# Register values of sixteen jobs per load instead of eight, loaded on TensorE ahead of the wait for rows

## What was changed

`LOADS` goes from 8 to 16. The tables are unchanged; a load starts at jobs 0, 16, 32 ... of a sort and at job 157, where the tail jobs begin, so both engines, which use the same two helpers, fetch up to 16 values at a time. On TensorE the load is taken out of `sum_job` into `job_slots`, which is called before the wait for the rows of a beat; VectorE's place for its load stays as it was.

```diff
-LOADS = 8
+LOADS = 16
...
-            def sum_job(g, p):
-                n = NTH[g, p]
+            def job_slots(g, p):
                 if load_starts(p):
                     _, values = nc.values_load_multi_w_load_instructions(
                         slot_all[0:1, load_of(g, p)], [mybir.EngineType.PE], min_val=0, max_val=(RING - 1) * D,
                         skip_runtime_bounds_check_because="a number below 64 times 256")
                     slots.update(((g, p + i), v) for i, v in enumerate(values))
+
+            def sum_job(g, p):
+                n = NTH[g, p]
                 slot = slots.pop((g, p))
                 bank_of, deep = job_bank(n)
...
                         if p == 0:
                             pe.wait_ge(s_off, g + 1)
+                        job_slots(g_, p)
                         if p < TILES and p % TB == 0:
                             beat = beat_of(g, p)
                             pe.wait_ge(s_g[beat % SLOTS], rows_landed(beat))
                         sum_job(g_, p)
...
                     for t in tails_of(n):
+                        job_slots(SORTS - 1, TILES + t)
                         sum_job(SORTS - 1, TILES + t)
```

## The computation

```python
# layer 0: rows of edge_attr are added up by their edge's source node
agg = jnp.zeros_like(x).at[src].add(edge_attr)
h = relu(concat([x, agg, attention(x, u)]) @ W1.T + b1) ; x = x + h @ W2.T + b2
# layer 1: rows of the node table, gathered by source, are added up by destination
ht = relu(h @ W1 + b1) ; msg = sigmoid(w * ht[src] + b_param)
fsum = segment_sum(msg, dst, num_segments=6250)
c = (log(s / (1 - s)) - b_param) / w            # s = clip(fsum)
out = relu(normalise(concat([ht, c]) @ Wn + bn)) ; x = h + out
```

## Where the time went without the edit

| | |
|---|---|
| time before, median of 3 | 2474.07 us (2472.96 to 2475.93) |
| the profiled execution's own time | 2469.86 us |
| its span | 2468.1 us, 35853 instructions |
| TensorE busy | 2023.8 us (82%), granted clock 0.915 of full |
| VectorE busy | 1891.4 us (77%) |
| ScalarE busy | 1412.7 us (57%) |
| GpSimd busy | 1621.9 us (66%) |

### One profiled run, no edit

How to read it: one execution, slowest core, us unless ns; L and a number is a source line. 1 busy time by engine, 2 the same in 40 slices (tenths; PEclk the granted TensorE clock), 3 DMA queues, 4 the chain that set the end, 5 groups by cost and what they waited for, 6 DMA issues and landing times.

```text
span 2468.1 us, 35853 instructions
## 1 busy us (share of the span) xinstructions
PE 2023.8 (82%) x8987; PEld 1408.4 (57%) x8987; DVE 1891.4 (77%) x4857; ACT 1412.7 (57%) x4944; POOL 1621.9 (66%) x1656
## 2 busy tenths in 40 slices
PE   5778888889889889877986777986987887798885
PEld 3355566566556556645875555654654555575564
DVE  7867768978978987896776777798698788763377
ACT  5554466557458547655347444854664564485476
POOL 0077777777777777772027777777777777777703
PEclk6588899999989999999998888999998999899998
DMA  5043434444444444342547343443343343345438
GB/s 157 5 117 109 116 113 123 118 120 114 118 119 115 117 120 119 108 120 58 157 141 255 103 118 103 115 120 99 115 120 101 112 115 109 108 134 147 140 89 151
DMA packets 143877, 292.20 MB, mean 118 GB/s; under 512 B 31227, under 2 KB 73963, under 8 KB 143659
## 3 DMA queue, kind: packets, MB, share of 16 engines
q0 software_dynamic: 80800, 211.13, 31.2%
q1 hardware_dynamic: 61211, 76.68, 9.8%
q10 hardware_dynamic: 1668, 2.11, 0.3%
HBM read 250.46 MB, written 39.33 MB: 117 GB/s over the span
## 4 chain that ended last, share of the span: by engine, by line
PE 42%; DVE 26%; issue 11%; DMA 8%; POOL 7%; ACT 3%; DVEq 2%; SPq 1%; ACTq 0%; POOLq 0%
PE bank L1393 41%; DVE agg L1193 13%; POOL store L631 7%; DMA store<-g_table,idx_all 3%; DVE hits L1122 3%; DMA store<-in_edge_attr,idx_all 3%; DVE oh L1126 2%; DVE store L1126 2%; DVEq L1185 1%; DVE oh L1118 1%; DVE hit L1118 1%; DVE cum L1079 1%; DMA w1bT<-turned_scratch 1%; DVE store L1330 1%; ACT oh L822 1%
## 5 line engine op out<-in xcount | busy, mean ns | idle before, releaser
L1393 PE MATMUL bank<-store,oh 128*128 (+1 forms) x4900 | 1319.9, 403 | 313.7 <-DVE agg L1193 107.7
L1393 PEld LDWEIGHTS bank<-store,oh 128*128 128x128 f32 (+1 forms) x4900 | 832.6, 186 | 677.2 <-issue 358.4
L1193 DVE TENSOR_TENSOR agg<-bank,agg 128x256 f32 x2050 | 863.2, 421 | 385.8 <-PE bank L1393 288.6
L631 POOL DMA_INDIRECT store<-in_edge_attr,idx_all x785 | 776.9, 990 | 354.1 <-issue 149.9
L631 POOL DMA_INDIRECT store<-g_table,idx_all x785 | 768.0, 978 | 242.5 <-issue 154.4
L822 ACT ACTIVATE oh<-dist 128x128 f32<-128x128 f32 x2050 | 527.7, 301 | 457.2 <-PE bank L1393 433.3
L814 ACT ACTIVATE dist<-iota,nloc_all 128x128 f32<-128x128 f32 x2050 | 648.2, 387 | 88.1 <-DVE nloc_all L1167 85.3
L1122 DVE TENSOR_TENSOR hits<-iota,ttab 125x628 f16<-125x628 f16 x400 | 192.3, 481 | 0.0
L1393 PE MATMUL bank<-oh,hit 125*128 125x314 f16 x800 | 167.3, 336 | 28.2 <-DVE oh L1126 27.6
L1126 DVE TENSOR_TENSOR oh<-hits,v 125x628 f16<-125x628 f16 x400 | 185.2, 483 | 3.6
L1126 DVE TENSOR_TENSOR store<-hits,v 125x628 f16<-125x628 f16 x400 | 184.9, 484 | 4.0
(11 more groups left out here) (207 smaller groups left out, 1880.7 us busy)
## 6 DMA issues: line engine op xcount, KB each, us to landing
store<-in_edge_attr,idx_all POOLq DMA_INDIRECT x785
store<-g_table,idx_all POOLq DMA_INDIRECT x785
store<-in_x SPq DMA_DIRECT2D x48, 256.0 KB, 3.8
pre_scratch<-late SPq DMA_DIRECT2D x25, 256.0 KB, 2.5
store<-pre_scratch SPq DMA_DIRECT2D x25, 256.0 KB, 2.7
turned_scratch<-oh SPq DMA_DIRECT2D x25, 256.0 KB, 3.6
g_table<-store SPq DMA_DIRECT2D x25, 256.0 KB, 3.8
w1bT<-turned_scratch SPq DMA_DIRECT2D x25, 256.0 KB, 3.2
```

Source lines behind the costliest of these rows:

```text
L631: gp.indirect_dma_start(out=store[:, at % RING * D:(at % RING + 1) * D], out_offset=None, in_=table_dram, in_offset=bass.IndirectOffsetOnA ...
L1193: dve.tensor_tensor(to, job_bank(n)[0][:, 0:D], to, ALU.add).wait_op(s_mm, n + 1, "sem-ge").then_inc(s_acc, 1)
L1393: return pe.matmul(o, l, r, start=start, stop=stop, skip_group_check=skip)
```

## On the chip

New time over old: 1.0029, so close to no change.

The kernel after takes 2477.85 us (median of 28 runs, 2472.26 to 2485.98) beside 2470.52 us before, measured together (28 runs, 2466.02 to 2476.3): a ratio of 1.0029, 95% interval 1.0022 to 1.0037. It is slower by 7 us; 2451 us was forecast.

What follows compares the result with a forecast made beforehand. Two alternating loops were taken to bound the sorts: gather, matmul and GpSimd's next descriptors; TensorE's matmuls and VectorE's adds. Gains of 14 us, half of 14 us and 2 us, some 23 of 2474, gave 2451 us, range 2436 to 2468.

Steps and rivals of the forecast that it cites:

- Sixteen cost about the same as eight: Register loads on both engines: a load of sixteen values was expected to cost about the 0.59 us of smaller loads.
- 14 us of the chain, of which the prediction kept half: VectorE: 130 of 270 loads fall away, 14 us of the loads' 30 us on the chain; perhaps half remains.
- The rival that was named: VectorE: sixteen registers load as two or cost twice, blocking adds for 1.2 us; 2480 us; slower outcomes together 0.05.
- The term for TensorE's load leaving the stretch between landing and matmul: TensorE: half of 72 row waits carry a load, 36 x 0.65 = 23 us, of which 14 us counted as gain.
- milder counter-case: Freed time is filled by the next wait, as rows come no sooner than GpSimd issues them; 2470 us, no own chance.
- The small term for TensorE's fewer loads: TensorE: removed loads outside row waits cost up to 0.59 us each, mostly hidden by queued matmuls and VectorE; 2 us gain.

## Review

### Why the prediction was wrong

**The cause of the loss is VectorE's longer stop.** A load of sixteen registers took 1.10 us, one of eight 0.59 us and one of four 0.34 us, and VectorE fetches registers while its preceding instruction runs, so an add of 0.42 us hides up to 0.40 us of a load. Per sixteen values 0.70 us stays visible with one load, twice 0.19 us with two, and none with four loads, where an add stands ahead. Over the whole trace 67 us of VectorE's loads lay beyond the instruction ahead before the change and 104 after it, 100 with loads of eight in pairs, and 23 with loads of four: the times below go the same way. With sixteen values on VectorE alone (TensorE at eight, its load ahead of the wait) the kernel took 1.0034 of before (1.002 to 1.0048), with eight on both 0.9991 (0.9981 to 1.0). With VectorE's old loads of eight merely bunched in pairs, each second one right behind the first, it took 1.0034 (1.0019 to 1.005) as well, and with four at a time 0.9972 (0.9958 to 0.9986). The whole change measured 1.0029 (1.0022 to 1.0037).

**"Sixteen cost about the same as eight" was the step that failed.** The prediction took this from loads of three, five and eight values, whose minimum lay within 6 ns of the median. That row holds no sixteen, and it doesn't split the loads by size. Split by size, the trace of before has 0.59 us for five and for eight values and 0.78 for three (on TensorE; those three start at job 157 of the sort), and that of after 1.10 for thirteen and for sixteen. A flat cost between five and eight wasn't a flat cost beyond: the time goes up by 0.25 us for each group of four values begun, and five and eight both are two groups. So 130 loads fewer on VectorE did not free 14 us of the chain, of which the prediction kept half: VectorE's loads took 11 us less in sum, 157.2 after 168.6, and the part that could not be hidden grew by 36 us.

**The rival that was named, a load that costs twice and holds up VectorE's adds in one block, was the right mechanism** and all that is slower had been given 5%. It was priced at 2480 us, 1.0024 of the 2474.07 known then, near the measured 1.0029; its assumption that two of 0.6 us were partly hidden is what the chain shows.

**The term for TensorE's load leaving the stretch between landing and matmul (14 us) had the wait right and its worth wrong.** The 0.77 us after every second landing became 0.12 after every landing of the stretch looked at. On the chain of before 23 landings, not 36, had a load behind them, some 15 us, so the 14 us did stand there; what failed is that taking them off the chain would shorten the kernel by as much. But the move alone, at eight values, brought 0.1% (0.9991, 0.9981 to 1.0), and at sixteen 0.15% (1.0044 without the move, 1.0029 with it), neither clear of noise. With the move alone TensorE's waits for rows rose from 140.0 to 236.9 us and those for VectorE's adds fell from 107.7 to 34.1; in sum, its idle time ahead of the matmuls went from 400 to 409 us. The trace offers a reason: GpSimd, whose gathers fetch the rows, hardly stops. Before, in the second stage:

```profile
L631 POOL DMA_INDIRECT store<-g_table,idx_all x785 | 768.0, 978 | 242.5 <-issue 154.4 <-PE bank L1393 84.4 <-DMA g_table<-store 3.7
```

768.0 us busy and 242.5 us between, about 0.31 us a gather, fill the 1006 us from its first gather to its last. The stage took 1005.9 us by that measure before, 1006.2 with the move alone, 1005.9 with fours on VectorE, 1007.2 after, and at most 1009.9 in any kernel traced. With a median of 0.946 us and gaps of 0.305 us, 785 gathers would need 982 us, an estimate, so at most 24 us was to be had there. This is the prediction's milder counter-case, the rows come no sooner than GpSimd issues them; it was read from the traces and no kernel with faster gathers was run.

**The small term for TensorE's fewer loads (2 us) did not show.** Sixteen on TensorE alone took 0.9999 of before and eight 0.9991, both with the load ahead of the wait, so there the larger load gave no gain either, and no clear loss. TensorE waited 212 us for rows there; that this leaves room for stops of 1.1 us is argued and not shown.

**Where the loss stands.** In the steps that do two jobs the adds took 12.8 us longer (544.6 to 557.4), in those that do one job 7.2 us less (1357.3 to 1350.1). A step with two jobs took 1.42 us on average before and 1.45 after, longer than the 1.25 us in which GpSimd makes a gather (0.946 and 0.305), so TensorE and VectorE set its length and a longer stop shows. A step with one job took 1.245 and 1.239 us, the pace of the gathers, and there TensorE caught up with rows that had landed meanwhile. The other kernels show the same exchange: 561.8 and 1342.6 us with VectorE's loads in pairs, 541.1 and 1357.7 with fours. This is read from the sums; no kernel took the two kinds of steps apart.

**What stays open** is how the rest comes to the end of the kernel. Of the 8.8 us between the two profiled executions 4.1 lie in the first stage (1014.8 us from first to last gather before, 1018.9 after), 1.3 in the second, and 2.8 behind the last gather (122.9 to 125.7). In the first stage, 100 to 1150 us, GpSimd waited for TensorE up to 1.4 us after, which it never did for over 0.3 before. Before, and then after:

```profile
POOL store L631 <- PE bank L1393: 88.9, 292, 0.3
```

```profile
POOL store L631 <- PE bank L1393: 92.8, 297, 1.4
```

But with sixteen on TensorE alone GpSimd waited up to 1.3 us too, and its first stage took 1019.0 us, though that kernel measured 0.9999. So these waits aren't shown to be the way in which VectorE's stop makes the kernel longer.

### What to carry to other kernels

Fetching more registers in one load saves little when its time grows with their number; size the load so that it hides under the instruction ahead of it, even if the loads together then take longer. Here loads of sixteen cost 0.3 to 0.4%; that four beat eight (0.9972 and 0.9991) isn't clear of noise. A load ahead of a wait rather than behind it cost nothing here and won 0.2% at most: price such a move by what paces the stretch, here an engine that issued gathers almost without a gap. Before a cost is carried from one size to another, split its row by size and look whether it holds any case as large.

### What the runs showed of the hardware

A register load (TENSOR_LOAD) of four values took 0.34 us, of five or eight 0.59, of thirteen or sixteen 1.10, on VectorE; on TensorE the same within 0.01 us for the sizes that it ran. Twenty loads of a single value, in the kernel with fours, took 0.32. Within 0.02 us these medians are 0.09 us and 0.25 us for each group of four values begun, and not a cost for each value: thirteen took as long as sixteen, and five as long as eight. The three values that begin at job 157 took 0.78 us on TensorE and at least 0.75 on VectorE, more than five or eight that begin at a multiple of eight; whether that is their place wasn't tried.

On VectorE a load ran beside the instruction ahead of it: 0.40 us of it beside an add of 0.42 us. Two loads of eight back to back cost the kernel as much as one of sixteen (1.0034 of before each).

A gather of 128 rows took GpSimd 0.946 us (median), with 0.305 us between two of them.

The Trainium skill, in "DMA: Bandwidth & Descriptors", section "Latency and other measured facts", gives a floor of about 600 ns for a tensor_load. It doesn't say of how many values. Loads of five and eight agree with that (0.59 us), but 0.34 us for four lies well below it: here the measurement decides, and it is no floor for these loads.
